# The q/k/v projection ahead of an attention, reordered: each engine's steps moved half a chunk later

## The chip, the cores and the metric

One NeuronCore of a Trainium2 chip runs the whole program. The metric is the device time of one execution in microseconds, the median over a few executions. Every time called "the profile's" comes from one further execution under the hardware profiler.

## The reference

Six layers act one after another on `x`, 4 sequences of 1024 tokens with 128 features, in float32: a routed feed-forward layer, a 16-head attention, the same feed-forward layer again, a mixture of 64 experts, a scan attention, and the experts again. Only the attention's front end is touched:

```python
def rms_norm(x, w):
    ms = jnp.mean(x * x, axis=-1, keepdims=True)
    return x * jax.lax.rsqrt(ms + EPS) * w

h = _layernorm(x)                      # over the 128 features of a token
q = rms_norm(heads(h @ Wq.T), qn_w)    # 16 heads of 8 features
k = rms_norm(heads(h @ Wk.T), kn_w)
v = heads(h @ Wv.T)
```

Attention follows: `softmax(q k^T / sqrt(8)) v`, then a projection and a residual sum.

## The kernel before

The 4096 tokens are 32 tiles of 128 tokens. `stage_qkv` takes them as 8 chunks of 4 tiles (`CHUNKS`, `CT`), and each chunk as two half chunks of 2 tiles: half chunk `g = 2c + v`, so 16 of them. All engines run programs of their own, held together by semaphores written out by hand. A half chunk passes through this chain:

1. VectorE normalizes the 4 tiles of a chunk into `h` (`dve_apply`, L145), two chunks ahead.
2. TensorE turns them upright into `ps_tr` (`pe_transpose`, L153), and ScalarE copies them to `hT` (`act_hT`, L158), one chunk ahead.
3. TensorE multiplies 2 tiles by the joined weights of q, k and v into `ps_q[:, v]` (L1242). Below this is the projection of g. `ps_q` has room for two half chunks.
4. ScalarE squares the q and k part (L1200, "squares"), then copies the v part to `vx` (L1202).
5. VectorE sums the squares per head (L1168, "sums"); ScalarE takes the root (L1208, "root"); VectorE inverts it (L1173, "inverse") and multiplies q and k by it into `qk` (L1177, "product").
6. TensorE turns `qk` into `ps_T` (L1229, `turned`), and ScalarE copies a whole chunk of it to `qkT` (L1190, `evacuate`, two instructions).
7. For the first sequence (chunks 0 and 1) GpSimd splits `qkT` into bf16 parts (L1078 to L1084, four instructions for each of four pieces), and after the last piece SyncE issues 36 DMAs that lay out the first three pairs of heads in `QT` and `KT` (L1095, L1096). The stage ends when these have landed and all engines are done.

The projection of g waits until the product of g - 2 and the copy of v of g - 2 are done, because it writes the same half of `ps_q`:

```python
if g >= 2:
    pe.wait_ge(s_n, g - 1)      # products of 0 .. g-2
    pe.wait_ge(s_v, g - 1)
```

In the kernel before, VectorE's order is: sums(g), inverse(g), product(g), sums(g+1) and so on. ScalarE's is: squares(g), v(g), root(g), and behind the root of an even g it evacuates the chunk before. TensorE's is: projection(g), turned(g-1).

Ahead of this, after the first two chunks are normalized, VectorE writes ones into all of `KT` (L1161) and into one column of each head of `vx` (L1162).

Of the kernel before, what the change touches and what calls it, by code (L numbers as in the profile page):

```python
# [14 lines left out]
ALU = mybir.AluOpType  # L15
ACT = mybir.ActivationFunctionType
AX = mybir.AxisListType
ds = bass.ds

P = 128  # L20
D = 128
B, N = 4, 1024
T = B * N
TILES = T // P
CT = 4
CW = CT * P
CHUNKS = TILES // CT
# [11 lines left out]
def bcast(ap, at, n):  # L39

    dims = [list(x) for x in ap.ap]
    dims.insert(at, [0, n])
    return bass.AP(ap.tensor, ap.offset, dims)
# [1001 lines left out]
H, DH = 16, 8  # L1045
# [53 lines left out]
def stage_qkv(nc, sems, W, K, A):  # L1099

    X, ident = K["X"], K["ident"]
    qkT, vx = A["qkT"], A["vx"]
    st = ExitStack()
    with st:
        m = Pool_(nc, st, sems, "qkv")
        norm = Norm(m, K)
        w = m.sb("w", [P, 3 * D])
        nw = m.sb("nw", [P, 2])
        sq = m.sb("sq", [P, 2, 2, 2 * D])
        ms = m.sb("ms", [P, 2, 2, 2 * H])  # L1110
        rr = m.sb("rr", [P, 2, 2, 2 * H])
        qk = m.sb("qk", [P, 2, 2, 2 * D])
        reps = m.sb("reps", [P, 1])
        r1 = m.sb("r1", [P, CW])
        ps_q = m.ps("ps_q", [P, 2, 2, CW])
        ps_T = m.ps("ps_T", [P, 2, CW])
        s_w = m.sem("s_w")
        s_wo = m.sem("s_wo")
        s_c = m.sem("s_c")
        s_p = m.sem("s_p")  # L1120
        s_sq = m.sem("s_sq")
        s_ms = m.sem("s_ms")
        s_rt = m.sem("s_rt")
        s_rc = m.sem("s_rc")
        s_n = m.sem("s_n")
        s_v = m.sem("s_v")
        s_tT = m.sem("s_tT")
        s_eT = m.sem("s_eT")
        s_st = m.sem("s_st")
        s_one = m.sem("s_one")  # L1130
        s_ld = [m.sem(f"s_ld{i}") for i in range(RING - 1)]
        block = st.enter_context(nc.Block())

        @block.sync
        def _(sp):
            sp.dma_start(w[:, :], W["wqkv"]).then_inc(s_w, 16)
            sp.dma_start(nw[:, :], W["nw"]).then_inc(s_w, 16)
            sp.dma_start(A["wo"][:, :], W["wo"]).then_inc(s_wo, 16)
            sp.dma_start(A["sel"][:, :, :], W["sel"]).then_inc(s_wo, 16)
            sp.wait_ge(s_one, 2)  # L1140
            sp.wait_ge(s_st, 16)
            for i in range(RING - 1):
                load_pair(sp, A, i, s_ld[i])
            sp.wait_ge(s_wo, 32)
            for i in range(RING - 1):
                sp.wait_ge(s_ld[i], LOADS)

        @block.gpsimd
        def _(pool):
            for c in range(2):  # L1150
                for r in range(2):
                    pool.wait_ge(s_eT, 2 * c + r + 1)
                    pool_parts(nc, pool, K, A, r1, s_st, 2 * c + r, r, 0, c * CW, CW)

        @block.vector
        def _(dve):
            nc.vector.memset(reps[:, :], RMS_EPS).then_inc(s_c, 1)
            norm.dve_all(nc)
            norm.dve_apply(nc, 0, 0)
            norm.dve_apply(nc, 1, 1)  # L1160
            nc.vector.memset(A["KT"][:, :, :], 1.0).then_inc(s_one, 1)  # L1161
            nc.vector.memset(vx[:, :, :, DH:DH + 1], 1.0).then_inc(s_one, 1)  # L1162

            for c in range(CHUNKS):
                for v in range(2):
                    g = 2 * c + v
                    dve.wait_ge(s_sq, g + 1)
                    nc.vector.tensor_reduce(out=ms[:, v], in_=sq[:, v].rearrange("p t (h d) -> p t h d", d=DH),  # L1168
                                            axis=AX.X, op=ALU.add).then_inc(s_ms, 1)
                    if v == 0 and c + 2 < CHUNKS:  # L1170
                        norm.dve_apply(nc, c + 2, c % 2)
                    dve.wait_ge(s_rt, g + 1)
                    nc.vector.reciprocal(rr[:, v], ms[:, v]).then_inc(s_rc, 1)  # L1173
                    dve.wait_ge(s_rc, g + 1)
                    if g >= 2:
                        dve.wait_ge(s_tT, g - 1)
                    nc.vector.tensor_tensor(out=qk[:, v].rearrange("p t (h d) -> p t h d", d=DH),  # L1177
                                            in0=ps_q[:, v, :, 0:2 * D].rearrange("p t (h d) -> p t h d", d=DH),
                                            in1=bcast(rr[:, v], 3, DH), op=ALU.mult).then_inc(s_n, 1)

        @block.scalar
        def _(act):
            norm.act_all(nc)
            norm.act_hT(nc, 0, 0)
            act.wait_ge(s_c, 1)

            def evacuate(c):
                act.wait_ge(s_tT, 2 * c + 2)
                for r in range(2):
                    nc.scalar.activation(qkT[:, r, c * CW:(c + 1) * CW], ps_T[:, r, :], ACT.Copy,  # L1190
                                         scale=nw[:, r:r + 1]).then_inc(s_eT, 1)

            for c in range(CHUNKS):
                b, u = c // 2, c % 2
                for v in range(2):
                    g = 2 * c + v
                    act.wait_ge(s_p, g + 1)
                    if g >= 2:
                        act.wait_ge(s_ms, g - 1)
                    nc.scalar.activation(sq[:, v], ps_q[:, v, :, 0:2 * D], ACT.Square).then_inc(s_sq, 1)  # L1200
                    t = 4 * u + 2 * v
                    nc.scalar.activation(vx[:, b * H:(b + 1) * H, t:t + 2, 0:DH].rearrange("p h t d -> p t h d"),  # L1202
                                         ps_q[:, v, :, 2 * D:3 * D].rearrange("p t (h d) -> p t h d", d=DH),
                                         ACT.Copy).then_inc(s_v, 1)
                    if v == 0 and c + 1 < CHUNKS:
                        norm.act_hT(nc, c + 1, (c + 1) % 2)
                    act.wait_ge(s_ms, g + 1)
                    nc.scalar.activation(ms[:, v], ms[:, v], ACT.Sqrt, bias=reps[:, 0:1],  # L1208
                                         scale=1.0 / DH).then_inc(s_rt, 1)
                    if v == 0 and c:  # L1210
                        if c == 1:
                            act.wait_ge(s_w, 32)
                        evacuate(c - 1)
            evacuate(CHUNKS - 1)

        @block.tensor
        def _(pe):
            pe.wait_ge(s_w, 32)
            norm.pe_transpose(nc, 0, 0)

            def turned(g):
                c, v = g // 2, g % 2
                pe.wait_ge(s_n, g + 1)
                if v == 0 and c:
                    pe.wait_ge(s_eT, 2 * c)
                for j in range(2):
                    for r in range(2):
                        at = (2 * v + j) * P
                        last = nc.tensor.transpose(ps_T[:, r, at:at + P], qk[:, v, j, r * D:(r + 1) * D], ident[:, :])  # L1229
                last.then_inc(s_tT, 1)  # L1230

            for c in range(CHUNKS):
                if c + 1 < CHUNKS:
                    norm.pe_transpose(nc, c + 1, (c + 1) % 2)
                pe.wait_ge(norm.s_hT, c + 1)
                for v in range(2):
                    g = 2 * c + v
                    if g >= 2:
                        pe.wait_ge(s_n, g - 1)
                        pe.wait_ge(s_v, g - 1)  # L1240
                    for j in range(2):
                        last = nc.tensor.matmul(ps_q[:, v, j, 0:3 * D],  # L1242
                                                norm.hT[:, c % 2, (2 * v + j) * P:(2 * v + j + 1) * P], w[:, :],
                                                start=True, stop=True)
                    last.then_inc(s_p, 1)
                    if g:
                        turned(g - 1)
            turned(2 * CHUNKS - 1)


# [1370 lines left out]
```

## Time and profile before

| what | value |
|---|---|
| median of 3 executions | 1609.63 us (1607.97 to 1613.41) |
| the profiled execution | 1614.1 us |
| its span, first to last instruction | 1612.3 us |
| busy in the span | TensorE 1319.3 us (82%), VectorE 1091.1 (68%), ScalarE 823.5 (51%), GpSimd 280.5 (17%) |
| `stage_qkv` in the span | 216.7 to 284.3 us |

The span is 1.8 us shorter than the execution's own time: that lies around the first and the last instruction. The stage in question is 67.6 us, 4% of the whole. Three executions of the same kernel lie 5.4 us apart, so a difference of a few microseconds is at the edge of what can be told.

### The profile page before, as it was taken

The numbers are of one execution on the slowest core, as the hardware profiler recorded it, in microseconds if no ns is written. First come the engines' busy times: TensorE is split into PE (matmuls) and PEld (weight loads), VectorE is DVE, ScalarE is ACT, GpSimd is POOL, SyncE is SP. The second block draws the span as 40 slices with busy tenths as digits, with TensorE's granted clock in tenths as the row PEclk, the third lists the DMA queues.
The fourth block names the chain that finished last, engine by engine and source line by source line (L and its number), as shares of the span: only waits on it lengthen the run. The fifth ranks groups of instructions, "written<-read, shape, count | busy, mean of one in ns | idle before, by whom it ended". The sixth has DMA issues, their size and how long they took to land. (4 is left out here: it accounts for less than half of the span.)

```text
span 1612.3 us, 25187 instructions
## 1 busy us (share of the span) xinstructions
PE 1319.3 (82%) x8300; PEld 629.9 (39%) x8301; DVE 1091.1 (68%) x2050; ACT 823.5 (51%) x1754; POOL 280.5 (17%) x464
## 2 busy tenths in 40 slices
PE   5999736799999999999999996899983668656676
PEld 2567523122222222222222244677762463334645
DVE  5444467899999999999999834544444856223673
ACT  4222235288888888888888854332224202212420
POOL 0724432121012101210000000520443000000000
PEclk9999969599999999999999997999995788657578
DMA  7111122011111111111111006400112000000001
GB/s 233 49 32 49 46 69 30 11 21 26 26 25 25 25 25 25 25 25 25 25 25 25 5 4 199 148 23 11 52 46 65 2 4 7 0 0 2 11 1 53
DMA packets 50908, 60.50 MB, mean 38 GB/s; under 512 B 10928, under 2 KB 39312, under 8 KB 49520
## 3 DMA queue, kind: packets, MB, share of 16 engines
q1 hardware_dynamic: 46400, 50.09, 14.8%
q0 software_dynamic: 4352, 8.99, 1.7%
q8 instruction: 62, 1.02, 0.3%
q14 instruction: 46, 0.38, 0.1%
q10 hardware_dynamic: 48, 0.04, 0.0%
HBM read 32.80 MB, written 16.40 MB: 31 GB/s over the span
## 5 line engine op out<-in xcount | busy, mean ns | idle before, releaser
L1393 DVE TENSOR_REDUCE at_negm<-at_ps_s 128x1 f32<-128x1024 f32 x512 | 606.0, 1220 | 29.4 <-PE at_ps_s L1475 22.6
L1458 ACT ACTIVATE at_pT<-at_ps_p 128x512 f32<-128x512 f32 x1024 | 537.9, 603 | 95.3 <-PE at_ps_p L1488 91.2
L1475 PE MATMUL at_ps_s<-a_KT,a_QT 48*128 48x512 bf16 x1024 | 345.2, 397 | 5.6 <-DVE at_negm L1393 3.0
L1488 PE MATMUL at_ps_p<-a_QT,a_KT 50*128 50x512 bf16 x1024 | 319.7, 386 | 31.1 <-ACT at_pT L1458 25.1
L1509 PE MATMUL at_ps_o<-at_pT,a_vx 128*9 128x512 f32 x2048 | 269.2, 598 | 5.6 <-ACT at_oT L1446 5.6
L1488 PEld LDWEIGHTS at_ps_p<-a_QT,a_KT 50*128 50x128 bf16 x1024 | 76.9, 94 | 357.3 <-ACT at_pT L1458 327.8
L1475 PEld LDWEIGHTS at_ps_s<-a_KT,a_QT 48*128 48x128 bf16 x1024 | 75.3, 94 | 88.9 <-DVE at_negm L1393 70.2
L1362 POOL TENSOR_TENSOR at_mp<-at_negm,g_zero 128x16 bf16<-128x16 f32 x32 | 6.9, 215 | 583.5 <-DVE at_negm L1393 433.9
L2393 DVE RECIPROCAL sc_sq<-sc_sq 128x128 f32<-128x128 f32 (+11 forms) x27 | 20.3, 751 | 74.9 <-ACT sc_sq L2363 74.9
L1509 PEld LDWEIGHTS at_ps_o<-at_pT,a_vx 128*9 128x9 f32 x2048 | 31.6, 89 | 65.1 <-issue 55.4
L919 DVE TENSOR_TENSOR fbx_gu<-fbx_ps_b,fbx_sg 128x352 f32<-128x352 f32 x36 | 18.9, 525 | 50.2 <-ACT fbx_sg L895 50.2
L919 DVE TENSOR_TENSOR fax_gu<-fax_ps_b,fax_sg 128x352 f32<-128x352 f32 x36 | 18.9, 525 | 49.3 <-ACT fax_sg L895 49.3
L2320 PE MATMUL sc_ps_z<-s_E,g_XY 128*128 128x512 f32 (+14 forms) x54 | 28.9, 624 | 26.9 <-DVE s_E L2404 24.8
L413 POOL DMA_INDIRECT Hs<-fb_Hx,fb_slot x32 | 31.6, 986 | 106.1 <-DVE fb_slot L596 96.7
L2358 ACT ACTIVATE sc_sq<-sc_ps_z 128x512 f32<-128x512 f32 (+14 forms) x27 | 11.4, 422 | 68.0 <-PE sc_ps_z L2321 68.0
L2383 POOL COPY s_E<-s_E 128x4 f32<-128x4 f32 (+9 forms) x10 | 5.5, 552 | 203.8 <-DVE s_E L2404 203.7
L413 POOL DMA_INDIRECT Hs<-fa_Hx,fa_slot x32 | 31.0, 969 | 51.1 <-DVE fa_slot L596 41.6
L618 DVE TENSOR_TENSOR fbs_gu<-fbs_ps_b,fbs_silu 128x512 f32<-128x512 f32 (+1 forms) x24 | 16.6, 690 | 31.4 <-ACT fbs_silu L473 31.4
L854 POOL DMA_INDIRECT Yt<-fax_ys,fax_to x36 | 35.1, 976 | 13.1 <-issue 12.9
L854 POOL DMA_INDIRECT Yt<-fbx_ys,fbx_to x36 | 35.1, 976 | 12.8 <-issue 12.7
L473 ACT ACTIVATE fas_silu<-fas_ps_a 128x512 f32<-128x512 f32 (+1 forms) x24 | 14.2, 596 | 44.6 <-PE fas_ps_b L712 44.6
L895 ACT ACTIVATE fax_sg<-fax_ps_a 128x352 f32<-128x352 f32 x36 | 16.7, 463 | 38.6 <-PE fax_ps_b L969 38.6
(463 smaller groups left out, 2176.1 us busy)
## 6 DMA issues: line engine op xcount, KB each, us to landing
g_xwgu<-xwgu SPq DMA_DIRECT2D x4, 1536.0 KB
Hs<-fill SPq DMA_DIRECT2D x2, 2600.0 KB, 10.7
a_QT<-a_parts SPq DMA_DIRECT2D x64, 48.0 KB
a_KT<-a_parts SPq DMA_DIRECT2D x64, 48.0 KB
g_xwd<-xwd SPq DMA_DIRECT2D x4, 768.0 KB
g_w<-w SPq DMA_DIRECT2D x2, 1232.0 KB, 14.7
fa_hs<-Hs SPq DMA_DIRECT2D x18, 130.0 KB, 2.2
fb_hs<-Hs SPq DMA_DIRECT2D x18, 130.0 KB, 2.2
```

Source lines behind the costliest of these rows:

```text
L413: nc.gpsimd.indirect_dma_start(out=F["Hs"][:, :], out_offset=at, in_=Hx[:, t, :], in_offset=None).then_inc(s_sc, 16)
L618: nc.vector.tensor_tensor(out=gu[0:n, c % 2, j, :], in0=ps_b[0:n, k % 2, :], in1=silu[0:n, k % 2, :], op=ALU.mult).then_inc(s_gu, 1)
L854: nc.gpsimd.indirect_dma_start(out=F["Yt"][:, :], out_offset=at, in_=ys[:, v, w, :], in_offset=None).then_inc(s_st[v], 16)
L895: nc.scalar.activation(sg[:, w, :], ps_a[:, w, 0:I], ACT.Silu).then_inc(s_s, 1)
L919: nc.vector.tensor_tensor(out=gu[:, w, 0:I], in0=ps_b[:, w, 0:I], in1=sg[:, w, :], op=ALU.mult).then_inc(s_gu, 1)
L1393: nc.vector.tensor_reduce(out=negm[:, u, at:at + 1], in_=ps_s[:, h, :], axis=AX.X, op=ALU.max, negate=True).then_inc(s_mx, 1)
L1458: nc.scalar.activation(pT[:, (PT_ * i + s) % 3 * 4 + n, :], ps_p[:, k % SLOTS, :], ACT.Exp, scale=SCALE).then_inc(s_e, 1)
L1475: mm = nc.tensor.matmul(ps_s[:, h, half * CW:(half + 1) * CW], QT[r, i % RING, t * P:(t + 1) * P], KT[r, i % RING, half * CW:(half + 1) * ...
L1488: nc.tensor.matmul(ps_p[:, k % SLOTS, :], KT[r, i % RING, s * P:(s + 1) * P], QT[r, i % RING, half * CW:(half + 1) * CW], start=True, stop ...
L1509: last = nc.tensor.matmul(ps_o[g:g + DH + 1, :], vx[:, b * H + 2 * hp + h, s, :], pT[:, (PT_ * i + s) % 3 * 4 + n, :], start=(s == 0), sto ...
L2320: nc.tensor.matmul(flat(ps_z, g), Y[:, 0, :], view(left, b, per, n), start=True, stop=False)
L2393: nc.vector.reciprocal(r, r).then_inc(s_rc, 1)
```

## The change

Four things are edited, all in `stage_qkv`.

- VectorE takes one half chunk of lag: sums(g) first, then inverse and product of g - 1. ScalarE likewise: squares(g), then root(g-1), then v(g); it evacuates behind odd half chunks in place of even ones. TensorE turns `qk` of g - 2 behind the projection of g, in place of g - 1.
- Of each chunk's 4 tiles ScalarE normalizes the last (`Identity` with a scale and a bias, the bias in a new tile `shift` that VectorE computes once), and VectorE the other three.
- GpSimd writes the ones into `KT` and `vx` at the start of the stage.
- `norm.dve_apply` and `norm.pe_transpose` are replaced by the local `centred` and `upright`.

```diff
         def _(pool):
+            nc.gpsimd.memset(A["KT"][:, :, :], 1.0).then_inc(s_one, 1)
+            nc.gpsimd.memset(vx[:, :, :, DH:DH + 1], 1.0).then_inc(s_one, 1)
...
         def _(dve):
             nc.vector.memset(reps[:, :], RMS_EPS).then_inc(s_c, 1)
             norm.dve_all(nc)
-            norm.dve_apply(nc, 0, 0)
-            norm.dve_apply(nc, 1, 1)
-            nc.vector.memset(A["KT"][:, :, :], 1.0).then_inc(s_one, 1)
-            nc.vector.memset(vx[:, :, :, DH:DH + 1], 1.0).then_inc(s_one, 1)
...
+            nc.vector.scalar_tensor_tensor(out=shift[:, :], in0=K["mv"][:, :, 0], scalar=-1.0, in1=norm.rstd[:, :],
+                                           op0=ALU.mult, op1=ALU.mult).then_inc(s_shift, 1)
+
+            def centred(c):
+                dve.wait_ge(norm.s_tr, c + 1)
+                for j in range(CT - 1):
+                    t = c * CT + j
+                    nc.vector.tensor_scalar(out=norm.h[:, c % 2, j, :], in0=X[:, t, :], scalar1=K["mv"][:, t, 0:1],
...
+            def scaled(g):
+                v = g % 2
+                dve.wait_ge(s_rt, g + 1)
+                nc.vector.reciprocal(rr[:, v], ms[:, v]).then_inc(s_rc, 1)
+                dve.wait_ge(s_rc, g + 1)
+                if g >= 2:
+                    dve.wait_ge(s_tT, g - 1)
+                nc.vector.tensor_tensor(out=qk[:, v].rearrange("p t (h d) -> p t h d", d=DH),
...
+            centred(0)
+            centred(1)
+            for g in range(2 * CHUNKS):
+                c, v = g // 2, g % 2
+                dve.wait_ge(s_sq, g + 1)
+                nc.vector.tensor_reduce(out=ms[:, v], in_=sq[:, v].rearrange("p t (h d) -> p t h d", d=DH),
+                                        axis=AX.X, op=ALU.add).then_inc(s_ms, 1)
+                if g:
+                    scaled(g - 1)
+                if v == 0 and c + 2 < CHUNKS:
+                    centred(c + 2)
+            scaled(2 * CHUNKS - 1)
...
+            for g in range(2 * CHUNKS):
...
+                nc.scalar.activation(sq[:, v], ps_q[:, v, :, 0:2 * D], ACT.Square).then_inc(s_sq, 1)
+                if g:
+                    rooted(g - 1)
+                t = 4 * u + 2 * v
...
+                if v == 0 and c + 1 < CHUNKS:
+                    norm.act_hT(nc, c + 1, (c + 1) % 2)
+                    if c + 2 < CHUNKS:
+                        centred(c + 2)
+                if v == 1 and c:
+                    if c == 1:
+                        act.wait_ge(s_w, 32)
+                    evacuate(c - 1)
+            rooted(2 * CHUNKS - 1)
             evacuate(CHUNKS - 1)
...
+            def upright(c):
+                pe.wait_ge(s_hv, (c + 1) * (CT - 1))
+                pe.wait_ge(s_ha, c + 1)
...
                     last.then_inc(s_p, 1)
-                    if g:
-                        turned(g - 1)
+                    if g >= 2:
+                        turned(g - 2)
+            turned(2 * CHUNKS - 2)
             turned(2 * CHUNKS - 1)
```

## Rows read from the trace of the kernel before

**Rows 1.** The cores: span and mean granted TensorE clock.

```profile
core 0: 1612.3 us, clock 0.893
```

**Rows 2.** Timeline, a steady chunk: start us, us, engine, line, operation, count, idle before.

```profile
263.85 0.95 PEld L1242 LDWEIGHTS qkv_ps_q<-qkv_w,qkv_hT 128*128 128x128 f32 x4
263.96 1.46 PE L1242 MATMUL qkv_ps_q<-qkv_w,qkv_hT 128*128 128x384 f32 x4
...
264.57 0.69 DVE L1177 TENSOR_TENSOR qkv_qk<-qkv_ps_q,qkv_rr 128x512 f32<-128x512 f32 x1
...
265.32 0.66 PE L1229 MATMUL qkv_ps_T<-g_ident,qkv_qk 128*128 128x128 f32 x4
...
265.45 0.60 ACT L1200 ACTIVATE qkv_sq<-qkv_ps_q 128x512 f32<-128x512 f32 x1 [1.50 <-PE qkv_ps_q L1242]
...
266.08 0.69 DVE L1168 TENSOR_REDUCE qkv_ms<-qkv_sq 128x64 f32<-128x512 f32 x1 [0.82 <-ACT qkv_sq L1200]
...
266.68 1.11 DVE L145 TENSOR_SCALAR qkv_h<-g_X,g_mv,qkv_rstd 128x128 f32<-128x128 f32 x4
...
269.98 0.55 DVE L1173 RECIPROCAL qkv_rr<-qkv_ms 128x64 f32<-128x64 f32 x1 [0.41 <-ACT qkv_ms L1208]
...
270.57 0.69 DVE L1177 TENSOR_TENSOR qkv_qk<-qkv_ps_q,qkv_rr 128x512 f32<-128x512 f32 x1
```

**Rows 3.** Timeline, the start of the stage.

```profile
218.34 0.35 DVE L129 RECIPROCAL qkv_rstd<-qkv_std 128x32 f32<-128x32 f32 x1 [1.46 <-ACT qkv_std L136]
218.73 2.14 DVE L145 TENSOR_SCALAR qkv_h<-g_X,g_mv,qkv_rstd 128x128 f32<-128x128 f32 x8
...
219.99 2.05 PE L153 MATMUL qkv_ps_tr<-g_ident,qkv_h 128*128 128x128 f32 x8 [25.42 <-DVE qkv_h L145]
...
221.67 3.47 DVE L1161 MEMSET a_KT<- 128x4096 bf16 x1 [0.80 <-issue]
...
221.83 4.35 PE L1242 MATMUL qkv_ps_q<-qkv_w,qkv_hT 128*128 128x384 f32 x8
...
230.56 2.08 PE L1242 MATMUL qkv_ps_q<-qkv_w,qkv_hT 128*128 128x384 f32 x4
```

**Rows 4.** Timeline, the end of the stage.

```profile
277.74 1.46 PE L1242 MATMUL qkv_ps_q<-qkv_w,qkv_hT 128*128 128x384 f32 x4
...
282.30 0.66 PE L1229 MATMUL qkv_ps_T<-g_ident,qkv_qk 128*128 128x128 f32 x4 [2.09 <-DVE qkv_qk L1177]
283.00 1.26 ACT L1190 ACTIVATE a_qkT<-qkv_ps_T,qkv_nw 128x512 f32<-128x512 f32 x2 [2.06 <-PE qkv_ps_T L1229]
```

**Rows 5.** Timeline, a chunk while GpSimd works.

```profile
239.73 1.04 POOL L1078 TENSOR_TENSOR a_parts<-a_qkT,g_zero 128x512 bf16<-128x512 f32 x1
239.90 4.54 DVE L145 TENSOR_SCALAR qkv_h<-g_X,g_mv,qkv_rstd 128x128 f32<-128x128 f32 x4
```

**Rows 6.** Timeline, start of an expert stage: a GpSimd memset beside VectorE.

```profile
1231.32 1.80 POOL L1718 MEMSET mam_XT<- 128x2048 f32 x1 [4.32 <-POOLq L2530]
...
1231.44 0.11 DVE L1645 MEMSET mar_base<- 128x64 f32 x1
1231.47 1.74 DVE L1646 TENSOR_SCALAR mar_far<-g_ident 128x128 bf16<-128x128 f32 x1
...
1233.36 0.19 DVE L1650 SCALAR_TENSOR_TENSOR mar_shift<-g_mv,mar_rstd 128x32 f32<-128x32 f32 x1
1233.59 3.18 ACT L1735 ACTIVATE mae_H<-g_X,mar_shift,mar_rstd 128x128 f32<-128x128 f32 x8 [0.65 <-DVE mar_shift L1650]
```

**Rows 7.** Timeline, GpSimd's parts (first) and SyncE's 36 DMA issues (first, last).

```profile
235.02 1.04 POOL L1078 TENSOR_TENSOR a_parts<-a_qkT,g_zero 128x512 bf16<-128x512 f32 x1 [22.52 <-ACT a_qkT L1190]
...
253.84 0.90 SPq L1095 DMA_DIRECT2D a_QT<-a_parts  x1
...
279.93 0.64 SPq L1096 DMA_DIRECT2D a_KT<-a_parts  x1
```

**Rows 8.** Timeline, a projection at the low clock and the squares behind it.

```profile
256.81 2.59 PE L1242 MATMUL qkv_ps_q<-qkv_w,qkv_hT 128*128 128x384 f32 x4
...
259.45 0.60 ACT L1200 ACTIVATE qkv_sq<-qkv_ps_q 128x512 f32<-128x512 f32 x1 [3.19 <-PE qkv_ps_q L1242]
```

**Rows 9.** Busy time by stretch: us, PE busy, granted clock, DMA share, GB/s.

```profile
1376.00:1384.00 8.00, 3.94 (x28) 1.00 0.01 2
1384.00:1392.00 8.00, 5.52 (x20) 0.59 0.00 0
1392.00:1400.00 8.00, 4.64 (x24) 0.50 0.00 0
```

More of the change, by code:

```diff
@@ L1113, in stage_qkv @@
         reps = m.sb("reps", [P, 1])
+        shift = m.sb("shift", [P, TILES])
         r1 = m.sb("r1", [P, CW])
@@ L1117, in stage_qkv @@
         s_w = m.sem("s_w")
+        s_shift = m.sem("s_shift")
+        s_hv = m.sem("s_hv")
+        s_ha = m.sem("s_ha")
         s_wo = m.sem("s_wo")
@@ L1158, in _ @@
             norm.dve_all(nc)
-            norm.dve_apply(nc, 0, 0)
-            norm.dve_apply(nc, 1, 1)
-            nc.vector.memset(A["KT"][:, :, :], 1.0).then_inc(s_one, 1)
-            nc.vector.memset(vx[:, :, :, DH:DH + 1], 1.0).then_inc(s_one, 1)
[L1164 to L1179, printed above, removed]
@@ new lines, in _ @@
+            nc.vector.scalar_tensor_tensor(out=shift[:, :], in0=K["mv"][:, :, 0], scalar=-1.0, in1=norm.rstd[:, :],
[5 more added lines that the diff above has]
+                    nc.vector.tensor_scalar(out=norm.h[:, c % 2, j, :], in0=X[:, t, :], scalar1=K["mv"][:, t, 0:1],
+                                            scalar2=norm.rstd[:, t:t + 1], op0=ALU.subtract, op1=ALU.mult
+                                            ).then_inc(s_hv, 1)
@@ new lines, in scaled @@
+            def scaled(g):
[6 more added lines that the diff above has]
+                nc.vector.tensor_tensor(out=qk[:, v].rearrange("p t (h d) -> p t h d", d=DH),
+                                        in0=ps_q[:, v, :, 0:2 * D].rearrange("p t (h d) -> p t h d", d=DH),
+                                        in1=bcast(rr[:, v], 3, DH), op=ALU.mult).then_inc(s_n, 1)
@@ L1183, in _, with centred, rooted @@
             norm.act_all(nc)
+            act.wait_ge(s_shift, 1)
+            def centred(c):
+                act.wait_ge(norm.s_tr, c + 1)
+                t = c * CT + CT - 1
+                nc.scalar.activation(norm.h[:, c % 2, CT - 1, :], X[:, t, :], ACT.Identity, bias=shift[:, t:t + 1],
+                                     scale=norm.rstd[:, t:t + 1]).then_inc(s_ha, 1)
+            def rooted(g):
+                act.wait_ge(s_ms, g + 1)
+                nc.scalar.activation(ms[:, g % 2], ms[:, g % 2], ACT.Sqrt, bias=reps[:, 0:1], scale=1.0 / DH
+                                     ).then_inc(s_rt, 1)
+            centred(0)
+            centred(1)
             norm.act_hT(nc, 0, 0)
@@ L1191, in evacuate @@
                                          scale=nw[:, r:r + 1]).then_inc(s_eT, 1)
-            for c in range(CHUNKS):
+            for g in range(2 * CHUNKS):
+                c, v = g // 2, g % 2
                 b, u = c // 2, c % 2
[L1195 to L1213, printed above, removed]
+                act.wait_ge(s_p, g + 1)
+                if g >= 2:
+                    act.wait_ge(s_ms, g - 1)
+                nc.scalar.activation(sq[:, v], ps_q[:, v, :, 0:2 * D], ACT.Square).then_inc(s_sq, 1)
+                if g:
+                    rooted(g - 1)
+                t = 4 * u + 2 * v
+                nc.scalar.activation(vx[:, b * H:(b + 1) * H, t:t + 2, 0:DH].rearrange("p h t d -> p t h d"),
+                                     ps_q[:, v, :, 2 * D:3 * D].rearrange("p t (h d) -> p t h d", d=DH),
+                                     ACT.Copy).then_inc(s_v, 1)
+                if v == 0 and c + 1 < CHUNKS:
[7 more added lines that the diff above has]
+            rooted(2 * CHUNKS - 1)
             evacuate(CHUNKS - 1)
@@ L1218, in _ @@
             pe.wait_ge(s_w, 32)
-            norm.pe_transpose(nc, 0, 0)
+            def upright(c):
+                pe.wait_ge(s_hv, (c + 1) * (CT - 1))
+                pe.wait_ge(s_ha, c + 1)
+                for j in range(CT):
+                    last = nc.tensor.transpose(norm.ps_tr[:, c % 2, j * P:(j + 1) * P], norm.h[:, c % 2, j, :],
+                                               ident[:, :])
+                last.then_inc(norm.s_tr, 1)
+            upright(0)
             def turned(g):
@@ L1233, in _ @@
                 if c + 1 < CHUNKS:
-                    norm.pe_transpose(nc, c + 1, (c + 1) % 2)
+                    upright(c + 1)
                 pe.wait_ge(norm.s_hT, c + 1)
@@ L1245, in _ @@
                     last.then_inc(s_p, 1)
-                    if g:
-                        turned(g - 1)
+                    if g >= 2:
+                        turned(g - 2)
+            turned(2 * CHUNKS - 2)
             turned(2 * CHUNKS - 1)
```

## The prediction, made before the changed kernel had run

> **What bounds the kernel now.** I began with the cores and the page: one core, its TensorE granted 0.893 of full clock over 1612.3 us [rows 1], and its own time of 1614.1 us. TensorE's 82% says nothing about this stage, so I went to the stage's timeline. It runs from 216.7 to 284.3 us, and a gain or loss there can come out one to one, because nothing of the attention starts before all engines have left it: the last work is the copy at 283.00, over at 284.26 [rows 4], and TensorE goes on 0.3 us later.
>
> In the timeline the reader should look for what each engine waits for. From 257 on, a chunk takes 6.0 us: the products at 264.57 and 270.57 are those of two odd half chunks in a row [rows 2]. No engine is full. The chain of a half chunk is what turns round, and two chains overlap, since `ps_q` holds two half chunks: 3.0 us for a half chunk, though the chain alone is longer. Earlier the chunks are slower. While GpSimd makes its parts (235.0 to 253.8), the four normalizations of a chunk take 4.54 us instead of 1.11 [rows 5, 2]: each of the four ends about when a GpSimd instruction does. From the third projection (230.56) to the sixteenth (277.74) are 47.2 us for 13 half chunks, 3.63 each [rows 3, 4].
>
> A second chain runs beside it: first copy of `qkT`, GpSimd's 16 instructions from 235.02, SyncE's 36 issues from 253.84 to 280.57 [rows 7], and a landing of some 2 us (an estimate from the weights' load in this stage, issued at 216.69 and read by TensorE at 219.96). It ends near 282.6, only 1.7 us ahead of the stage.
>
> **The lag, which decides.** The projection of g+2 still waits for the product of g. In the new order VectorE does that product behind sums(g+1). Sums(g+1) wait for squares(g+1), and these for the projection of g+1. So projection(g+2) now stands behind the whole of projection(g+1), squares(g+1), sums(g+1), inverse(g), product(g). Before, product(g) stood ahead of sums(g+1), and two chains could overlap. The lag takes away what the two halves of `ps_q` gave. What it saves is the wait for the root, 0.41 us in front of each inverse [rows 2], as root(g) is finished during sums(g+1).
>
> The step of one half chunk, all from starts in [rows 2]:
> - product to TensorE's next instruction, 264.57 to 265.32: 0.75
> - weight load to matmul, 263.85 to 263.96: 0.11
> - projection to squares, 263.96 to 265.45: 1.49
> - squares to sums, 265.45 to 266.08: 0.63
> - sums to VectorE's next, 266.08 to 266.68: 0.60
> - inverse to product, 269.98 to 270.57: 0.59
>
> Sum 4.17 us. What lies beside it costs nothing: ScalarE's root, v copy, `hT` copy, its normalized tile and, in odd half chunks, two evacuations of 1.26 together; TensorE's turning, which waits for nothing new, as projection(g) has already waited for product(g-2). Thirteen steps give 54.2 us against 47.2: **+7.0**.
>
> **The start.** GpSimd begins its memset of `KT` at about 216.7. The price is not in the trace. The nearest row, 2048 float32 on GpSimd, took 1.80 us [rows 6]. By bytes `KT`'s 4096 bf16 are as much, 1.8 us; by elements 3.6. VectorE's memsets go by elements: 3.47 us for 4096 bf16 [rows 3] against 0.11 for 64 float32 [rows 6]. I take 3.6, and 0.45 for the 512 elements of `vx`: GpSimd is done at about 220.9. In the expert stage a normalization-like instruction of VectorE, which began 0.15 us behind such a memset, took 1.74 us and ended with it, while a small memset beside it ran freely in 0.11 [rows 6]. So the first tiles of chunk 0, due at 218.9 behind the 0.19 us of `shift`, end near 221.5 instead of 219.8, and the first transposes start at 221.6 instead of 219.99 [rows 3]: 1.6 us late (0 if the memset goes by bytes). ScalarE's tile is a cadence of 0.4 us [rows 6], done by then.
>
> The GPSIMD Engine Reference of the Trainium skill (§ Key points) says GpSimd also contends with VectorE instructions that read two SBUF tensors. `shift` is one, and no row shows it beside GpSimd: by that rule it would wait too, and with it ScalarE's tile, which would end near 221.1, still ahead of VectorE's three. The start would be 1.6 to 1.7 us late by the rule and by the row alike, and its bearing is that ScalarE's share of the tiles is no way round the memset.
>
> The first two projections (4.35 us together) then end at 227.8. Squares(1) follow, sums(1) at 228.4, inverse(0) at 229.05, product(0) at 229.6, and the third projection's weight load at 230.4. Before, that projection began at 230.56 [rows 3], its load at 230.34. So the late start is made up by what was wrong there before (VectorE's memsets pushed the first sums by 0.5 us, and the third projection sat behind the turning of the first): **+0.1**, or -1.5 with a memset by bytes.
>
> **The end.** From the weight load of the last projection: 1.60 to its squares; then ScalarE does root(14), v, the evacuation of chunk 6 (0.49 + 0.25 + 0.27 + 1.25) and only then root(15), so that inverse(15) starts 2.65 behind the squares, product(15) 0.59 later, the turning 0.75, the copy 0.70 and its 1.26 us. That is 7.55 us. Before, from 277.63 to 284.26 [rows 4]: 6.63. **+0.9.** Subtotal +8.0.
>
> **GpSimd's parts.** They still run 18.8 us beside the loop. Three tiles at 4.54 / 4 = 1.13 each [rows 5] are 3.4 us, starting 0.61 behind the product; the next sums are due 0.75 + 1.60 + 0.63 = 2.98 behind it, so they come 1.0 late. Undisturbed the three take 0.8 and are covered. GpSimd's 18.8 us meet two such groups at 8.3 us a chunk: **+2.1** (0 if only one tile of each group is held; 3.1 if three groups are met). ScalarE's fourth tile was worth 1.13 per chunk before, and is worth that here.
>
> **The clock.** A projection at the low level (1.2 GHz) puts its squares 2.64 us behind it, against 1.49 at the high one: 1.15 more [rows 8, 2]. The clock before fell to the low level at about 228.5, with TensorE idle from 226.2 to 228.8. In the new order TensorE is idle or turning in the same place, and I expect two half chunks at the low level there: **+2.3**. In the steady state TensorE would be busy about 4.8 us in 8.3. A row that is near this from the scan shows both outcomes: 3.94 us busy of 8 at the high level, then the fall, and then 4.64 of 8 at the low level throughout [rows 9]. In this stage at the low level it would be busy most of each half chunk, about 4.3 of 5.3, and such stretches have raised it again. So I take no more falls than the one, and keep 13 x 1.15 = 15 us, all low, as the upper bound.
>
> Sum: 7.0 + 0.1 + 0.9 + 2.1 + 2.3 = **+12.4 us**, 1614.1 to 1626.5 in the profile's terms, and 1609.6 to **1622** in those of the median.
>
> **Can the second chain hide it?** The first evacuation now follows projection 3 at about 235 to 236, the first copy is there at about 238, the second chunk's copies reach GpSimd when it has just finished the first's, so the parts end near 257, the issues near 284, the landing near 286. The compute path ends at 296 by the sum. So the DMAs are covered by 10 us, and set the end only if the lag costs little.
>
> **Rivals.**
> - *The halves go on overlapping, faster.* If the lag hid ScalarE's latency as intended and a step fell to VectorE's own work (0.60 + 0.59 + 0.61 + 0.4 for tiles, 2.2 us), 18 us would be gained on the compute path. What speaks for it is that the waits in front of VectorE's inverse and sums are the visible idle time. Against it is the order of waits above. It decides from a step of 3.4 us downward; and even then the chain of evacuation, parts and 36 issues, which can't start earlier than before, ends at 282.6 or later: 1608 to 1610, no measurable change. For faster by more than 5 us GpSimd's or SyncE's chain would have to shrink, and nothing does that. 3% for faster, which is mostly the spread of the runs.
> - *The loss is hidden or small.* A step near 3.6 with the DMA chain as the end near 286: 1610 to 1614. Against it is that all six terms of the step are rows. 9%.
> - *The clock stays low.* Each fall costs 1.15 per half chunk; eight to thirteen of them in place of two give 1629 to 1635. For it are the three rows of the scan. 20%.
> - *The forecast.* 1616 (no hold at the start, no delay by the parts, no low clock: +6.4) to 1627. 68%.
>
> About 0.3% of the time, 5 us, is what a measurement can tell from no change. Faster 3%, the same 9%, slower 88%. The range of 8 in 10 reaches from just under the forecast's own lower bound into the low-clock case: 1614.5 to 1633.
>
> **What would show it.** In the profile after: the projections 4.2 us apart where the clock is high, with each one's weight load released by VectorE's product; VectorE's sums behind ScalarE's squares with an idle time of about 0.5 to 1.2 us; no idle time between sums and inverse; the group L1168 with most of VectorE's waits, and ScalarE's squares with some 2 us in front of each. The first transposes at 221.6 tell the memset's price. GpSimd's first part near 238, and the last DMA landing before the last copy. Wrong would be projections 3 us apart, or a third projection long before 230; and if the granted clock is 0.5 in long stretches of the stage, the sum is too small by 1.15 us for each half chunk in them.

## The result, and the profile after

The changed kernel took 1630.5 us (median of 4 executions, 1623.22 to 1633.13) against 1608.8 us before (4 executions, 1605.61 to 1613.41): ratio 1.0114, 95% interval 1.0085 to 1.0144. It is slower, by 18 us by the ratio (14 to 23); the two medians lie 21.7 us apart. Repeated later with more executions (6 of it, 23 of before) the ratio was 1.0097 (1.0071 to 1.0124), or 16 us. The profiled executions, 1628.87 against 1614.1 us, differ by 14.8.

The profiled difference is all in the stage. It runs from 216.1 to the attention's first matmul at 299.50, 83.4 us; before, 216.69 to 284.57, 67.9 us: 15.5 us more. A timeline of one half chunk, in the kernel after (columns as in the rows before):

```profile
238.23 1.53 PE L1286 MATMUL qkv_ps_q<-qkv_w,qkv_hT 128*128 128x384 f32 x4 [1.77 <-issue]
...
239.80 0.60 ACT L1233 ACTIVATE qkv_sq<-qkv_ps_q 128x512 f32<-128x512 f32 x1 [1.90 <-PE qkv_ps_q L1286]
...
240.43 0.69 DVE L1192 TENSOR_REDUCE qkv_ms<-qkv_sq 128x64 f32<-128x512 f32 x1 [2.30 <-ACT qkv_sq L1233]
...
241.03 0.54 DVE L1179 RECIPROCAL qkv_rr<-qkv_ms 128x64 f32<-128x64 f32 x1
...
241.60 0.69 DVE L1183 TENSOR_TENSOR qkv_qk<-qkv_ps_q,qkv_rr 128x512 f32<-128x512 f32 x1
...
242.35 0.62 PEld L1286 LDWEIGHTS qkv_ps_q<-qkv_w,qkv_hT 128*128 128x128 f32 x3 [2.39 <-DVE qkv_qk L1183]
```

Projection, squares, sums, inverse, product, and then the next projection, whose weight load waited 2.39 us for that product: one chain with nothing beside it, 4.12 us from 238.23 to 242.35. In [rows 2] the same instructions of two half chunks overlap. The wait for the root in front of the inverse is gone, as the lag meant it to be; in its place stand these (waits of the stage: who for whom, us in total, times, longest):

```profile
ACT qkv_sq L1233 <- PE qkv_ps_q L1286: 41.8, 15, 4.4
DVE qkv_ms L1192 <- ACT qkv_sq L1233: 36.1, 14, 5.0
```

Before, these two sums were 17.4 and 10.3 us.

The start, against [rows 3, 6]:

```profile
216.09 3.51 POOL L1154 MEMSET a_KT<- 128x4096 bf16 x1 [4.18 <-POOLq L2556]
...
218.13 0.19 DVE L1165 SCALAR_TENSOR_TENSOR qkv_shift<-g_mv,qkv_rstd 128x32 f32<-128x32 f32 x1
218.25 3.11 DVE L1172 TENSOR_SCALAR qkv_h<-g_X,g_mv,qkv_rstd 128x128 f32<-128x128 f32 x6
...
219.55 1.15 POOL L1155 MEMSET a_vx<- 128x512 f32 x1
220.85 1.57 PEld L1259 LDWEIGHTS qkv_ps_tr<-g_ident,qkv_h 128*128 128x128 f32 x8 [26.32 <-issue]
...
222.65 4.49 PE L1286 MATMUL qkv_ps_q<-qkv_w,qkv_hT 128*128 128x384 f32 x8
...
229.91 1.53 PE L1286 MATMUL qkv_ps_q<-qkv_w,qkv_hT 128*128 128x384 f32 x4 [1.43 <-issue]
```

The memset goes by elements: 3.51 us for 4096 bf16, where the 2048 float32 of [rows 6] took 1.80. VectorE's first tiles, begun at 218.25, end only behind it. The first projection comes 6.55 us after the stage's start against 5.14 before, the third 13.8 against 13.9.

The second chunk under GpSimd's parts, against [rows 5]:

```profile
251.42 3.54 DVE L1172 TENSOR_SCALAR qkv_h<-g_X,g_mv,qkv_rstd 128x128 f32<-128x128 f32 x3
...
252.61 1.16 POOL L1080 TENSOR_TENSOR qkv_r<-a_qkT,a_parts 128x512 f32<-128x512 f32 x1
...
254.89 0.67 DVE L1192 TENSOR_REDUCE qkv_ms<-qkv_sq 128x64 f32<-128x512 f32 x1
256.05 0.69 DVE L1183 TENSOR_TENSOR qkv_qk<-qkv_ps_q,qkv_rr 128x512 f32<-128x512 f32 x1
```

The squares for those sums began at 253.15 and would have released them at 253.8; the sums started 1.1 us later, at 254.89, behind the three tiles. And a projection at the low clock, with the stretch of the loop (us, PE, PEld, DVE, ACT and POOL busy, granted clock, DMA share, GB/s):

```profile
256.85 2.90 PE L1286 MATMUL qkv_ps_q<-qkv_w,qkv_hT 128*128 128x384 f32 x4 [1.17 <-issue]
...
259.78 0.60 ACT L1233 ACTIVATE qkv_sq<-qkv_ps_q 128x512 f32<-128x512 f32 x1 [4.36 <-PE qkv_ps_q L1286]
```

```profile
222.00:295.00 73.00, 46.10 (x148) 27.05 (x146) 37.05 (x63) 31.19 (x75) 17.55 (x16) 0.81 0.14 17
```

Squares 2.93 us behind the projection, where 1.57 is normal in this kernel. A mean of 0.81 says that the clock was at its low level for 38% of the loop (0.19 of 0.5).

The kernel before was not free of this either. In its loop the clock fell three times, near 228, 245 and 256, and not at 228 alone (same columns):

```profile
230.00:232.00 2.00, 2.00 (x7) 1.41 (x6) 0.99 (x2) 0.00 (x0) 0.00 (x0) 0.55 0.00 0
...
246.00:248.00 2.00, 2.00 (x9) 1.77 (x8) 1.46 (x3) 0.35 (x1) 1.84 (x3) 0.50 0.00 0
...
256.00:258.00 2.00, 2.00 (x7) 1.49 (x6) 1.24 (x2) 0.26 (x1) 0.00 (x0) 0.50 0.44 48
```

### The profile page after: what moved, and what is told of

Its sections match the earlier page's. It is cut to its first block and busy times, and to the rows that moved or that the text cites. A ratio compares the mean times of both kernels' runs of the same rounds, so it can differ in the third digit from the quotient of the medians.

```text
span 1627.1 us, 25189 instructions
## 1 busy us (share of the span) xinstructions
PE 1325.6 (81%) x8294; PEld 630.2 (39%) x8301; DVE 1085.5 (67%) x2041; ACT 825.3 (51%) x1762; POOL 285.5 (18%) x466
## 5 line engine op out<-in xcount | busy, mean ns | idle before, releaser
L1554 PEld LDWEIGHTS at_ps_o<-at_pT,a_vx 128*9 128x9 f32 x2048 | 31.4, 88 | 65.1 <-issue 55.4
L1286 PE MATMUL qkv_ps_q<-qkv_w,qkv_hT 128*128 128x384 f32 x64 | 32.6, 647 | 23.7 <-DVE qkv_qk L1183 14.0
```

Of the source, the lines that this page charges most:

```text
L1286: last = nc.tensor.matmul(ps_q[:, v, j, 0:3 * D], norm.hT[:, c % 2, (2 * v + j) * P:(2 * v + j + 1) * P], w[:, :], start=True, stop=True)
L1554: last = nc.tensor.matmul(ps_o[g:g + DH + 1, :], vx[:, b * H + 2 * hp + h, s, :], pT[:, (PT_ * i + s) % 3 * 4 + n, :], start=(s == 0), sto ...
```

## The experiments

"Stage" is the time from the weights' DMA issue to the attention's first matmul in the one profiled execution (67.9 before, 83.4 after). A step is from squares to squares. Ratios are to the kernel before, run on the same chip in turn; the runs were made in three batches, each on another chip, so times of different batches are compared by their ratios only. Each stage and each list of steps is of one execution.

**The lag alone**, `e_lag_only`: the kernel before with the new order of all three engines.

```diff
 # against the changed kernel
-nc.gpsimd.memset(A["KT"]...); nc.gpsimd.memset(vx...)      # back on VectorE, behind centred(1)
-                for j in range(CT - 1):
+                for j in range(CT):                         # VectorE takes all four tiles
 ...                                                         # shift and ScalarE's tiles are gone
```

> The kernel before plus the lag of all three engines alone: VectorE still normalizes all four tiles and writes the ones. Lag theory (the order of product behind the next sums makes one serial chain of the half chunks): projections 4.17 us apart at the high clock, stage 81 to 86 us against 67.6 before and 83.1 after, time 13 to 20 us above before. Rival (the loss comes from GpSimd's memset at the start and the split of the tiles, the lag itself is neutral or a gain): stage within 3 us of 67.6. Beside the changed kernel I expect the first projection 1.4 us earlier and each group of normalizations under GpSimd's parts 1.1 us longer, so the same time within 3 us.

Measured: 1627.37 us against 1614.06, ratio 1.0094 (1.0068 to 1.012), stage 84.9. Six of its steps are 4.15 to 4.18 us; the rest, but for the first, are longer: they lie where the stage starts, where GpSimd holds a group, or where the clock is low. One of the six, with the same chain as in the changed kernel:

```profile
269.55 1.56 PE L1272 MATMUL qkv_ps_q<-qkv_w,qkv_hT 128*128 128x384 f32 x4 [1.80 <-DVE qkv_qk L1179]
...
271.14 0.60 ACT L1222 ACTIVATE qkv_sq<-qkv_ps_q 128x512 f32<-128x512 f32 x1 [2.56 <-PE qkv_ps_q L1272]
...
271.78 0.69 DVE L1190 TENSOR_REDUCE qkv_ms<-qkv_sq 128x64 f32<-128x512 f32 x1 [1.26 <-ACT qkv_sq L1222]
...
272.96 0.69 DVE L1179 TENSOR_TENSOR qkv_qk<-qkv_ps_q,qkv_rr 128x512 f32<-128x512 f32 x1
...
273.72 0.94 PEld L1272 LDWEIGHTS qkv_ps_q<-qkv_w,qkv_hT 128*128 128x128 f32 x4 [1.98 <-issue]
```

The lag alone brings the whole loss. The rival is out.

**Everything but the lag**, `e_nolag`:

```diff
-                if g:
-                    scaled(g - 1)
                 if v == 0 and c + 2 < CHUNKS:
                     centred(c + 2)
+                scaled(g)
 # ScalarE: squares(g), v, hT, rooted(g), evacuate(c-1) if v == 0, then centred(c + 2)
-                    if g >= 2:
-                        turned(g - 2)
+                    if g:
+                        turned(g - 1)
```

> The changed kernel with the order of before on VectorE, ScalarE and TensorE; ScalarE's tile in four (behind root and evacuation) and GpSimd's ones stay. Lag theory: steady chunks at 6.0 us or a little less, chunks under GpSimd's parts about 1.1 us shorter than before, first projection 1.4 us later than before; stage 65 to 67 us, total 1 to 3 us below before, which 5 rounds hardly tell from no change. Rival (memset and tile split are what costs): total stays 5 us or more above before.

Measured: 1614.27 us against 1614.06, ratio 1.0007 (0.9989 to 1.0025), stage 65.1. The loss is gone. The stage is 2.8 us shorter in the profile, which the times neither confirm nor deny; the clock fell once in its loop and three times before, so part of the 2.8 may be the clock's. Its end shows something else: ScalarE's last copy is over at 282.92, SyncE's last issue as well, and the attention starts at 284.81, so here the landing of the last load sets the end.

```profile
281.66 1.26 ACT L1222 ACTIVATE a_qkT<-qkv_ps_T,qkv_nw 128x512 f32<-128x512 f32 x2 [2.06 <-PE qkv_ps_T L1269]
282.28 0.64 SPq L1096 DMA_DIRECT2D a_KT<-a_parts  x1
...
284.81 1.04 PE L1515 MATMUL at_ps_s<-a_KT,a_QT 48*128 48x512 bf16 x4 [3.18 <-PEq L1104]
```

**Idle TensorE filled**, `e_fill`:

```diff
                     if g >= 2:
                         turned(g - 2)
+                    for _ in range(4):
+                        nc.tensor.matmul(norm.ps_tr[:, c % 2, 0:P], ident[:, :], ident[:, :], start=True, stop=True)
```

> The changed kernel with four 128-column matmuls of TensorE behind each half chunk (results unused, written where nothing is read), which fill about 1 us of its idle time. Clock theory (besides the lag, 5.7 us of the profiled loss are half chunks at the low level, about 1.3 us each, and how many there are differs from run to run): granted clock 1.0 through the loop, projections 4.17 apart, the last one near 72 us from the stage's start against 74.3, stage 77 to 79 us against 83.1, total 4 to 8 us under the changed kernel, and runs closer together than its 10 us. Rival (the clock is no more than a by-product; the filling delays the transposes): same time as the changed kernel or slower.

Measured: ratio 1.0064 (1.0046 to 1.0081), 10 us, with executions from 1622.25 to 1627.29; stage 78.4. The loop's stretch:

```profile
226.00:298.00 72.00, 51.10 (x284) 37.40 (x284) 39.11 (x66) 32.85 (x78) 17.55 (x16) 0.97 0.14 17
```

The clock stays up, and from the second squares on every step is 4.15 to 4.17 us except two, 5.07 and 5.25: the chunks whose tiles GpSimd holds. With 64 superfluous matmuls the stage is 5.0 us shorter than in the first profile of the changed kernel, and 2.0 shorter than in the second (below), which met fewer low stretches. In the times the gain is likely but not shown: 1.0064 here against 1.0097 for the changed kernel in the larger set, with intervals that overlap. What is left, 10.5 us of stage, is the changed kernel's loss without low stretches in its loop.

**Room for three half chunks**, `e_three`:

```diff
-        ps_q = m.ps("ps_q", [P, 2, 2, CW])
+        ps_q = m.ps("ps_q", [P, 3, 2, 2 * D])
+        ps_v = m.ps("ps_v", [P, 2, CW])            # and ps_tr one bank in place of two
...
-                        pe.wait_ge(s_n, g - 1)
+                        pe.wait_ge(s_n, g - 2)      # for g >= 3
```

> The changed kernel with room for three half chunks of q and k in PSUM (a bank each) in place of two, v kept in two banks of its own, the upright tiles in one bank in place of two; each tile's projection is two matmuls in place of one. The projection of g waits for the product of g-3 in place of g-2. Lag theory: the lag only needs a third slot; half chunks 2.3 to 2.6 us apart, the compute path ends by about 60 us from the stage's start, and the stage is set by GpSimd's parts and SyncE's 36 issues, 64 to 68 us: total within 4 us of before. Rival (the lagged order is slow in itself, by ScalarE's or TensorE's queue): steps stay near 4 us and the total stays 10 us or more above before.

Measured: 1610.17 us against 1614.06, ratio 0.9987 (0.9969 to 1.0004), stage 66.4. Steps are 1.8 to 3.5 us, 2.4 in the mean, but for two of 6.0 and 6.3 under GpSimd's parts. Two chains overlap again: in the lines below the projection at 258.33 starts ahead of the sums of the half chunk before it. So the lagged order is sound with one slot more. (This run also splits each tile's projection in two and has TensorE wait for `hT` ahead of the transposes, which its single bank asks for; both only add to TensorE's work and waits.) ScalarE's last copy is over at 60.4 us of the stage, and TensorE, done with its own at 275.2, waits 7.4 us for the loads to be issued and to land:

```profile
256.57 0.60 PE L1289 MATMUL qkv_ps_q<-qkv_w,qkv_hT 128*128 128x256 f32 x2
...
258.08 0.60 ACT L1234 ACTIVATE qkv_sq<-qkv_ps_q 128x512 f32<-128x512 f32 x1 [0.83 <-PE qkv_ps_v L1290]
...
258.33 0.60 PE L1289 MATMUL qkv_ps_q<-qkv_w,qkv_hT 128*128 128x256 f32 x2
...
258.71 0.69 DVE L1193 TENSOR_REDUCE qkv_ms<-qkv_sq 128x64 f32<-128x512 f32 x1 [0.93 <-ACT qkv_sq L1234]
...
259.89 0.69 DVE L1184 TENSOR_TENSOR qkv_qk<-qkv_ps_q,qkv_rr 128x512 f32<-128x512 f32 x1
...
280.05 0.64 SPq L1096 DMA_DIRECT2D a_KT<-a_parts  x1
282.58 1.04 PE L1523 MATMUL at_ps_s<-a_KT,a_QT 48*128 48x512 bf16 x4 [7.36 <-PEq L1104]
```

**The changed kernel again**, `e_after_again`, nothing edited.

> The changed kernel, nothing edited: a second profile and more runs beside the same runs of before. Serial-chain theory: projections 4.15 to 4.2 apart wherever the clock is high, as in the first profile; the number of half chunks at the low clock may differ (six in the first profile), each worth 1.3 to 1.4 us. Stage 78 us (none low) to 88; ratio to before 1.008 to 1.012. Rival (the second execution shows the same low half chunks, so the clock follows the kernel and not the moment): the same places within a half chunk.

Measured: 1628.35 us (1620.55 to 1634.65) against 1614.62, ratio 1.0097 (1.0071 to 1.0124). Its profiled execution is its fastest: stage 80.4. Nine steps are 4.15 to 4.18; two are 5.52 and two 5.04, where the first profile has three of 5.5 (the last of them by a low last projection), one of 6.6 and one of 4.9. Two of the four low ones are at the same half chunks as in the first profile and two are not, so at least part of the clock's share goes with the moment. The two steps that GpSimd could lengthen are 4.17 and 4.23 here: the projections ahead of them were slow, and the hold hid behind those.

**VectorE's lag undone, the others' kept**, `e_dve_now`:

```diff
-                if g:
-                    scaled(g - 1)
                 if v == 0 and c + 2 < CHUNKS:
                     centred(c + 2)
+                scaled(g)
```

> The changed kernel with VectorE's lag undone: sums, then inverse and product of the same half chunk; ScalarE and TensorE keep their lag. If it is VectorE's order alone that makes the chain serial: projections 3.0 us apart, stage near 67. If any engine's lag does it (root of g stands behind squares of g+1 on ScalarE, which stand behind the projection of g+1): step = 0.75 + 1.60 + 0.49 squares to root + 0.38 root to inverse + 0.58 = 3.8 us, 0.35 a half chunk less than the changed kernel, stage 5 us shorter at the same clock, total 4 to 6 us under the changed kernel.

Measured: 1623.85 us, ratio 1.006 (1.0038 to 1.0082), stage 74.8. Steps: 3.79 to 3.82 but for the first and two longer ones, 6.32 and 4.49, under GpSimd's parts. One of the 3.79:

```profile
259.79 1.53 PE L1284 MATMUL qkv_ps_q<-qkv_w,qkv_hT 128*128 128x384 f32 x4 [0.58 <-issue]
...
261.36 0.60 ACT L1231 ACTIVATE qkv_sq<-qkv_ps_q 128x512 f32<-128x512 f32 x1 [2.23 <-PE qkv_ps_q L1284]
...
261.85 0.34 ACT L1211 ACTIVATE qkv_ms<-qkv_ms,qkv_reps 128x64 f32<-128x64 f32 x1
...
262.22 0.55 DVE L1179 RECIPROCAL qkv_rr<-qkv_ms 128x64 f32<-128x64 f32 x1 [1.94 <-ACT qkv_ms L1211]
...
262.81 0.69 DVE L1183 TENSOR_TENSOR qkv_qk<-qkv_ps_q,qkv_rr 128x512 f32<-128x512 f32 x1
...
263.55 0.94 PEld L1284 LDWEIGHTS qkv_ps_q<-qkv_w,qkv_hT 128*128 128x128 f32 x4 [2.04 <-DVE qkv_qk L1183]
```

Now the inverse waits 1.94 us for a root that stands behind the next squares on ScalarE. So the lag of ScalarE and TensorE is enough to make the chain serial, by the root's place in ScalarE's order; VectorE's on top adds 0.35 us a step. VectorE's lag by itself was not run: that it too would be enough is argued from the order of waits.

**ScalarE takes the held chunks**, `e_after_act`:

```diff
+        own = lambda c: CT if c in (4, 5) else 1     # tiles of chunk c that ScalarE normalizes
```

> The changed kernel, with ScalarE normalizing all four tiles of chunks 4 and 5, the two chunks whose three tiles VectorE did while GpSimd made its parts. If VectorE's tiles were held by GpSimd's instructions: the two steps of 5.05 to 5.25 us (at the high clock) go back to 4.15, VectorE's 3.4 us groups are gone, ScalarE's 1.65 us per chunk are hidden, stage 2 us shorter than the changed kernel's at the same number of low half chunks; in total barely to be told. Rival (those steps are long because of the clock or ScalarE): they stay above 5.

Measured: 1625.25 us against 1613.38, ratio 1.009 (1.0067 to 1.0112), stage 79.6. The two held steps are 4.24 us each, where the filled kernel, at the same high clock, has 5.07 and 5.25: 1.8 us that were GpSimd's hold on VectorE. Other steps (4.66, 4.80, 5.09, 4.88, 5.52) carry a low clock, so the total tells little.

**The loads of QT first**, in the kernel before (`e_before_early`) and with three slots (`e_three_early`):

```diff
-            sp.wait_ge(s_st, 16)
-            for i in range(RING - 1):
-                load_pair(sp, A, i, s_ld[i])
+            for which, ready in ((0, 12), (1, 16)):      # 18 loads of QT, then 18 of KT
+                sp.wait_ge(s_st, ready)
+                for i in range(RING - 1):
+                    load_half(sp, A, i, s_ld[i], which)
```

> The kernel before with the same order of SyncE's loads alone. If before is set by the compute path (last copy over at 67.6 us of the stage, last load landed some 1.7 us earlier): SyncE done 4.7 us sooner, the stage unchanged within 0.5 us, total within 2 us of before. If the two chains end together and the DMAs matter: 1 to 4 us less.

Measured: 1611.04 us against 1614.62, ratio 0.9988 (0.9967 to 1.0009), stage 67.4: 0.5 us less, not to be told from none. Before, the compute path sets the end.

> The kernel with three slots for q and k, and SyncE issuing the 18 loads of QT as soon as GpSimd's third piece is done, the 18 of KT after the fourth, in place of all 36 in turn after the fourth. If with three slots the chain of parts and issues sets the end of the stage (66.4 us, last issue at 64.6, last copy of ScalarE over at 60.4): the issues end 4.7 us sooner, stage 61.5 to 63, total 8 us under before and 4 under the three slots alone. If the compute path sets it after all: no change against three slots.

Measured: 1609.8 us against 1614.62, ratio 0.997 (0.9951 to 0.9988), stage 62.8. This beats the kernel before by 5 us (I had expected 8), and with it the changed one. The two chains now end together:

```profile
249.78 13.57 SPq L1107 DMA_DIRECT2D a_QT<-a_parts  x18
...
263.39 12.83 SPq L1110 DMA_DIRECT2D a_KT<-a_parts  x18
...
278.21 1.27 ACT L1240 ACTIVATE a_qkT<-qkv_ps_T,qkv_nw 128x512 f32<-128x512 f32 x2 [2.52 <-PE qkv_ps_T L1289]
279.78 1.04 PE L1538 MATMUL at_ps_s<-a_KT,a_QT 48*128 48x512 bf16 x4 [1.61 <-PEq L1118]
```

The issues end at 276.2, the last copy at 279.5, and its step list has two of 7.45 and 7.66 us: the tiles held by GpSimd, which in a dense order are no longer covered (the next run tests this).

**All three edits together**, `e_best`: three slots, QT first, ScalarE's four tiles in chunks 4 and 5.

> Three slots, early loads of QT, and ScalarE's four tiles in chunks 4 and 5. With three slots the held tiles cost two steps of 7.5 us where 2.2 is normal, and the last copy at 62.5 us set the end. If the hold is the cause: last copy over by 55 to 58 us, then SyncE's last issue at 58.8 and its landing set the end at 60.5 to 61.5; total 6 to 9 us under before, 1 to 2 under the kernel without this edit. Rival (ScalarE becomes the bound): steps above 3 us throughout those chunks and no change.

Measured: 1611.38 us against 1613.38, ratio 0.9977 (0.996 to 0.9994), stage 60.9. In its profile ScalarE's last copy is over at 277.7, SyncE's last issue at 279.1 and the attention starts at 281.25: the DMA chain sets the end again. The two steps are 2.2 us now, but one of 6.6 is left, where chunk 6's tiles met the tail of the parts (3.46 us for three) and a stretch at the low clock followed. The stage is 1.9 us shorter than without this edit (62.8). The ratios of the two kernels overlap, so the times don't rank them; and 0.9977 is 4 us under before, not the 6 to 9 that I had expected from the stage, which is 7.0 us shorter.

## Why the prediction was right, and where it missed

*What bounds.* Right. Between these two profiles nothing outside the stage moved: the stage's difference is 15.5 us, the executions' 14.8. The forecast was +12.4: the clock came 4.1 us over its term, GpSimd's parts 0.8 under theirs, and the other terms came within 0.2. The median, 1630.5 against 1622, is further off than the stage's profile, and what the extra few microseconds are is not shown; the changed kernel's executions spread over 10 us, in the repetition over 14.

*The lag, +7.0.* Right in mechanism and size. I had a step of 4.17 us; the undisturbed ones are 4.15 to 4.18 in every profile with the full lag, and 3.80 where VectorE's is undone. Doing the lag alone brings the loss, undoing it alone removes it, and a third slot removes it with the lag kept. That is shown, not argued. What I had not said is that the lag of ScalarE and TensorE would cost nearly as much without VectorE's: with VectorE's lag undone the step is still 3.80.

*The start, +0.1.* Right as a sum: -0.05 (third projection at 13.81 us of the stage against 13.87). The memset of `KT` took 3.51 us against my 3.6; that of one column of each head of `vx` 1.15 against my 0.45, strided and beside VectorE; together the first projection is 1.4 us late and the first transposes are 1.5 (I had 1.6). The lag alone with the ones on VectorE has its first projection at 5.14.

By the rule of the Trainium skill that I weighed (GPSIMD Engine Reference, § Key points: contention with VectorE instructions in a 2-port perf mode or with two SBUF inputs) `shift` would have waited. For this memset the trace disagrees: `shift` started at 218.13, amid the memset, and took 0.19 us, as in [rows 6] with GpSimd idle. The next, one-input instruction was held; whether it ran in a 2-port mode no row shows.

*GpSimd's parts, +2.1.* Right at the high clock, where the two held steps are 5.07 and 5.25 against 4.16: 0.91 + 1.09 = 2.0 us, and they fall to 4.24 each when VectorE has no tiles there. But I had added this term to the clock's, and the two overlap: in the first profile the sums were 0.2 and 1.1 us late, 1.3 in all, as one hold fell beside a slow projection. Both held steps of the second profile are 4.17 and 4.23.

*The end, +0.9, and the clock, +2.3.* The end is right: with the clock up (`e_fill`) the last projection to the last copy takes 7.4 us against 6.5 before, +0.9. The clock is the step that missed, in size and in place. "I take no more falls than the one" was wrong twice. First, the kernel before had fallen three times in the same stretch and not once; [rows 8] lies in the third. So my 47.2 us already held some of the clock, and the term could only be what the change adds. Second, at the place where I had put it, the clock did not fall in either profile of the changed kernel. What differs there is that ScalarE took the squares of the second half chunk sooner and TensorE turned a chunk upright within the gap; that this is the reason is not shown. But it fell five times later, near 243, 257, 264, 281 and 287 in the first profile, and rose again within 3 to 7 us. TensorE had been idle for 0.8 to 2.2 us at a time in each half chunk of the loop. I had the rows of the scan, with a fall in them, and set their outcome aside as the upper bound.

The price was too small as well. A projection wholly at the low level puts its squares 2.93 us behind, against 1.57: 1.37 a step (5.52 against 4.15), where my price, from a row whose clock rose just before its end, was 1.15. The account of the first profile: thirteen steps from projection to projection take 60.45 us against 47.2, +13.3; less 7.0 for the lag and 1.3 for the hold leaves 5.0. The end is +2.3 in place of +0.9, 1.4 more by the low last projection. In all 6.4 us, against 2.3. This 6.4 is what the other terms leave, over and above what the clock cost before. It is put down to the clock because the filled kernel, with no low stretch in its loop, measures +10.5 us of stage and 1.0064 of time, where my sum without its clock term is 10.1 (0.8 of the 10.5 is at its start, which the filling itself delayed).

*The DMA chain.* Right that the compute path covered it: the last issue ended 66.8 us into the stage, the last copy 83.1. Right too that it was the floor for any gain as long as nothing shortens it: with three slots it set the end at 66.4, and with the loads of QT issued first the stage came down to 62.8.

*The rivals.* "The clock stays low" came part way; the others didn't happen. The first, overlap at 2.2 us a step, is nearly what `e_three` does (2.4), and it gave no more than the DMA chain allowed.

What stays open: whether the fall at a given half chunk follows anything in the kernel. Two profiles of the same program agree on two of the low half chunks and differ on the others, and two profiles can't tell more.

## What to carry to other kernels

Here a lag of one step needed one more buffer than the chain had. Before adding a lag, count, for each wait on a free buffer, which instruction releases it and what now stands ahead of that instruction in its own queue. If the next step's work stands there, two overlapping chains have become one, and the step is the sum of that loop's starts, which could here be read from the trace of the kernel before to a few hundredths of a microsecond. Price the clock by the granted clock of both kernels over the same stretch, since the kernel before may hold low stretches too. Look for the second chain (here the DMA issues) before you hope for the gain, and split its wait by what each load really needs.

## What the runs showed of the hardware that I had not expected

- With sixty-four matmuls of no use the granted clock in the loop was 0.97 of full, against 0.81 and 0.87 in the two profiles without them, and the lagged kernel's stage was 5.0 and 2.0 us shorter. Its executions lie within 5.0 us in place of 14, but those of `e_dve_now`, without any filling, lie within 5.6, so a steadying effect is not shown.
- A VectorE instruction with two SBUF inputs and one scalar (0.19 us) ran freely during a GpSimd memset that held a one-input `TENSOR_SCALAR` beside it until it ended (1.44 us for one that takes 0.34 later).
- A GpSimd memset of 512 float32 in steps of 9 took 1.15 us, while 4096 bf16 in a row took 3.51: 2.2 ns an element against 0.86. The two differ in count as well as in steps, and no run separates them; 2048 float32 in a row took 1.80, 0.88 an element.
- The stage ahead is the same program in all these kernels, and yet this one starts between 216.1 and 220.3 us in the profiled executions. What follows the stage, the same program too, took 1319.2 to 1328.8 us. These spreads of 4 and 10 us are larger than most of the smaller effects above, and the reason why a profiled stage tells more here than a median; but a stage is one execution, and that of the changed kernel was 83.4 and then 80.4.
